# One graph layer on Trainium2: attention denominators made once per row and head, inverted as 125x16, spread by ScalarE and turned by TensorE

## The chip, the cores and the metric

The kernel runs on one core of a Trainium2 chip. The metric is device time in microseconds of one launch. A core has five engines with instruction streams of their own, which wait for each other by semaphores only: TensorE (PE) multiplies matrices, loads its weights (PEld) and writes banks of PSUM; VectorE (DVE) and ScalarE (ACT) work on on-chip tiles and banks; GpSimd (POOL) and SyncE (SP) issue transfers here. Each stream runs in order.

## The reference

6250 nodes with 256 features go through a graph attention over 100,000 edges, a linear attention with a feed-forward part, and a mixture of six experts. The change is in the linear attention, with 8 heads of 32 features:

```python
q = (x @ Wq + bq).reshape(Bq, Lq, NHEAD, D_HEAD)
k = (x @ Wk + bk).reshape(Bq, Lq, NHEAD, D_HEAD)
v = (x @ Wv + bv).reshape(Bq, Lq, NHEAD, D_HEAD)
q_phi = _phi(q)                      # where(x > 0, x + 1, exp(x))
k_phi = _phi(k)
kv = jnp.einsum('blhd,blhe->bhde', k_phi, v)
k_sum = k_phi.sum(axis=1)
z = 1.0 / (jnp.einsum('blhd,bhd->blh', q_phi, k_sum) + 1e-06)
out = jnp.einsum('blhd,bhde,blh->blhe', q_phi, kv, z)
out = out.reshape(Bq, Lq, D_MODEL) @ Wo + bo
x = _layernorm(x + out, ln1_g, ln1_b)
```

The denominator is one number for each row and head: 6250 x 8 of them.

## The kernel before

The program is a row of blocks with a barrier of all engines between them. The first block sorts the edges, makes the keys, values and their sums, and ends with the attention stage. The second gathers neighbours for the graph attention and runs the feed-forward part; the experts follow.

The attention stage works on 25 chunks of 250 rows, features on partitions: a tile of 128 x 500 holds features 0 to 127 of 250 rows and behind them features 128 to 255 of the same rows. Each engine runs its own body once per chunk c (`attention`); where TensorE's body handles chunk c it already turns and multiplies chunk c+1. The order is that in which the bodies are written. One chunk takes these steps:

- VectorE, `prepare` (L755): normalises the rows of chunk c+2 into `xs`, two instructions.
- TensorE, `xt` (L978): turns `xs` into a bank, four transposes. ScalarE, `attend_in` (L868): copies it out.
- TensorE, `q` (L988): multiplies by the query weights, four matmuls in two passes each (eight instructions, the "query block"). ScalarE, `attend_q` (L874, L876): exponential and Relu, two each. VectorE, `phi` (L731): joins them into `phiq`.
- TensorE, `numden` (L996, L997): the numerators, by a block-diagonal `kv_bd`, and the denominators, by a block-diagonal `ks_bd`. Each head's denominator comes out 32 times, once on each partition of the head, so that numerators and denominators have the same 128 x 500 shape.
- ScalarE, `denominators` (L882): adds 1e-6 and moves the denominators into `att`. VectorE, `divide`: a reciprocal of 128x500 (L736) and a product with the numerators (L738).
- TensorE, `o` (L1005): multiplies `att` by the output weights (eight instructions, the "output block").
- VectorE, `attend_sum`: adds the input rows (L743) and the bias (L259), takes statistics (L262, L267); ScalarE, `root` (L288, L290): the inverse deviation. One chunk later VectorE, `attend_norm` (L275, L281), writes the normalised rows, which SyncE stores.

## Time and profile before

| | us |
|---|---|
| median of 3 runs | 3004.45 (3000.95 to 3005.76) |
| the profiled execution | 3000.49 |
| its span | 2998.8 |
| attention stage, first preparation to last norm | 683.3 to 1012.7 |
| busy in that stage: TensorE, VectorE, ScalarE | 219.1, 235.2, 81.0 |
| TensorE's granted clock over the whole span | 0.855 |
| TensorE's granted clock in that stage | 0.76 |

Times are counted from the span's start. A granted clock of 1.0 is TensorE's 2.4 GHz, 0.5 is 1.2 GHz; a value between them in a longer stretch is a mixture of the two. In the rows, an instruction's idle time before it, in brackets, names what ended it. Busy time says nothing on which engine a stage waits for: that is read from the waits and from the order in time.

### The profile page before, as it was taken

The numbers are of one execution on the slowest core, as the hardware profiler recorded it, in microseconds if no ns is written. First come the engines' busy times: TensorE is split into PE (matmuls) and PEld (weight loads), VectorE is DVE, ScalarE is ACT, GpSimd is POOL, SyncE is SP. The second block draws the span as 40 slices with busy tenths as digits, with TensorE's granted clock in tenths as the row PEclk, the third lists the DMA queues.
The fourth block names the chain that finished last, engine by engine and source line by source line (L and its number), as shares of the span: only waits on it lengthen the run. The fifth ranks groups of instructions, "written<-read, shape, count | busy, mean of one in ns | idle before, by whom it ended". The sixth has DMA issues, their size and how long they took to land. (4 is left out here: it accounts for less than half of the span.)

```text
span 2998.8 us, 49394 instructions
## 1 busy us (share of the span) xinstructions
PE 2273.3 (76%) x11139; PEld 1893.5 (63%) x11139; DVE 1985.9 (66%) x6589; ACT 1373.9 (46%) x3902; POOL 1432.3 (48%) x1316
## 2 busy tenths in 40 slices
PE   0688502996666499989989999998999844399895
PEld 0344302995445387878878787887877733277774
DVE  7766549776777767777777777777777644144442
ACT  3344232002222266766667666766666644133332
POOL 1000001440000377777777777777777526634544
PEclk9999855557777689999989999999999866599998
DMA  3000395000000234333333333334343244335543
GB/s 121 18 28 27 107 342 158 6 6 18 21 20 20 62 107 109 106 109 105 105 108 105 109 106 108 106 105 108 105 109 102 82 140 111 88 74 81 83 81 51
DMA packets 168713, 266.65 MB, mean 89 GB/s; under 512 B 38123, under 2 KB 118076, under 8 KB 168452
## 3 DMA queue, kind: packets, MB, share of 16 engines
q0 software_dynamic: 80656, 164.96, 22.9%
q1 hardware_dynamic: 43538, 53.64, 6.0%
q10 hardware_dynamic: 44258, 45.55, 4.9%
q14 instruction: 217, 1.78, 0.2%
q8 instruction: 44, 0.72, 0.1%
HBM read 176.49 MB, written 88.72 MB: 88 GB/s over the span
## 5 line engine op out<-in xcount | busy, mean ns | idle before, releaser
L1090 POOL DMA_INDIRECT area<-wh_table,area x1040 | 1047.8, 1008 | 653.8 <-POOLq L419 337.0
L1317 PE MATMUL bank<-area 128*126 128x258 f32 x2080 | 538.5, 405 | 1.7 <-DVE acc_mem L1201 0.8
L1317 PEld LDWEIGHTS bank<-area 128*126 128x126 f32 x2080 | 397.9, 202 | 59.0 <-ACT area L1262 2.2
L1262 ACT ACTIVATE area<-area 128x126 f32<-128x126 f32 x1040 | 330.2, 388 | 131.0 <-issue 116.6
L1308 PEld LDWEIGHTS bank<-area 125*128 125x128 f32 x2080 | 279.8, 201 | 166.8 <-issue 130.1
L1119 DVE TENSOR_SCALAR area<-iota_row,area 128x126 f32<-128x126 f32 x1040 | 371.9, 361 | 17.4 <-DVE area L1112 3.8
L494 POOL DMA_INDIRECT sorted_slots<-area x28 | 81.9, 2927 | 587.6 <-issue 503.3
L1308 PE MATMUL bank<-area 125*128 125x2 f32 x2080 | 267.6, 251 | 117.5 <-DVE area L1191 117.2
L1253 ACT ACTIVATE area<-iota_row,area 128x126 f32<-128x126 f32 x1040 | 327.3, 389 | 0.1
L959 PE MATMUL bank<-area 128*106 128x128 f16 x784 | 176.0, 402 | 152.2 <-DVE area L687 152.2
L1239 ACT ACTIVATE area<-bank 125x512 f32<-125x512 f32 x260 | 155.1, 596 | 279.2 <-DVE area L1129 274.5
L959 PEld LDWEIGHTS bank<-area 128*106 128x106 f16 x784 | 175.6, 275 | 152.8 <-issue 152.8
L1772 POOL DMA_INDIRECT out_dram<-area x108 | 169.9, 1573 | 203.5 <-DMA out_dram<-area 107.9
L1201 DVE SCALAR_TENSOR_TENSOR acc_mem<-acc_mem,area,bank 125x258 f32 x260 | 125.5, 483 | 170.0 <-PE bank L1317 151.9
L1336 PE MATMUL bank<-area 128*128 128x250 f32 x800 | 207.5, 405 | 0.0
L1347 PE MATMUL bank<-area 128*125 128x256 f32 x800 | 197.1, 389 | 0.0
L1129 DVE TENSOR_REDUCE area<-bank 125x1 f32<-125x512 f32 x260 | 177.1, 681 | 28.4 <-PE bank L1299 28.4
L1299 PE MATMUL bank<-ident,area 128*126 128x128 f32 x1040 | 165.6, 284 | 11.0 <-DVE area L1119 11.0
L1480 POOL DMA_INDIRECT moe_rows<-area x100 | 120.8, 1208 | 92.4 <-ACT area L1628 53.4
L1336 PEld LDWEIGHTS bank<-area 128*128 128x128 f32 x800 | 153.5, 202 | 15.8
L1821 DVE SCALAR_TENSOR_TENSOR area<-bank,area 128x256 f32<-128x256 f32 x108 | 47.5, 480 | 172.3 <-PE bank L1918 148.8
L1299 PEld LDWEIGHTS bank<-ident,area 128*126 128x126 f32 x1040 | 135.6, 149 | 33.0 <-DVE area L1119 12.1
(317 smaller groups left out, 4012.1 us busy)
## 6 DMA issues: line engine op xcount, KB each, us to landing
moe_rows<-area ACTq DMA_DIRECT2D x2, 19932.0 KB, 93.3
area<-wh_table,area POOLq DMA_INDIRECT x1040
area<-moe_rows SPq DMA_DIRECT2D x54, 264.0 KB, 2.7
wh_table<-area SPq DMA_DIRECT2D x50, 126.0 KB
xn<-in_x_dram SPq DMA_DIRECT2D x25, 250.0 KB
x_rows<-area SPq DMA_DIRECT2D x25, 250.0 KB
area<-x_rows SPq DMA_DIRECT2D x25, 250.0 KB
out_dram<-xn SPq DMA_DIRECT2D x5, 1250.0 KB
```

Source lines behind the costliest of these rows:

```text
L959: last = T.matmul(bank[k % 2][0:HI, 0:2 * LO], oh_hi[k % 2][:, :, c], vl[k % 2][:, :, :, c].rearrange("p v l -> p (v l)"), start=(c == 0), ...
L1090: g.indirect_dma_start(out=gath[:, s % RG, t, :], out_offset=None, in_=table, in_offset=bass.IndirectOffsetOnAxis(ap=idx_tab[:, s * GT + t ...
L1119: ins = V.tensor_scalar(xm[:, b, t, :], iota_row[:, :], row_tab[:, bass.ds(at(s, GT, t), 1)], fdc[:, b, t:t + 1], ALU.is_equal, ALU.mult)
L1129: V.tensor_reduce(gmax[0:R, b:b + 1], bank[XT[j % 2]][0:R, :], AX.X, ALU.max).then_inc(d_m, 1)
L1253: last = A.activation(dist[:, b, t, :], iota_row[:, :], ACT.Abs, bias=row_tab[:, bass.ds(at(s, GT, t), 1)], scale=-1.0)
L1262: last = A.activation(sm[:, b, t, :], dist[:, b, t, :], ACT.Exp, bias=e4[:, b, t:t + 1], scale=-10000.0)
L1299: last = T.transpose(bank[XT[j % 2]][0:RW, t * L:(t + 1) * L], xm[:, b, t, :], ident[:, :])
L1308: last = T.matmul(bank[QE][:, 2 * t:2 * t + 2], hot[0:R, b, t * L:(t + 1) * L], frm[0:R, b, :], start=True, stop=True)
L1317: last = T.matmul(bank[US][0:RW, 0:WROW], sm[:, b, t, :], gath[:, j % RG, t, :], start=(t == 0), stop=(t == GT - 1))
L1336: last = T.matmul(bank[HB[p % 2]][:, i * CH:(i + 1) * CH], w_1[:, k, f * 128:(f + 1) * 128], x1T[:, k, :], start=(k == 0), stop=(k == 1))
L1347: last = T.matmul(bank[AB][0:R, r * D:(r + 1) * D], hT[:, f, r * R:(r + 1) * R], w_2[:, f, :], start=(f == 0), stop=(f == 7))
L1772: g.indirect_dma_start(out=out, out_offset=bass.IndirectOffsetOnAxis(ap=rowi[:, j % RB6, s, MW - 2:MW - 1], axis=0), in_=yo[:, j % 3, s, : ...
```

## The change

The denominators are made once per row and head. A matmul with `phiq` as its weights and a narrow `ks8` (8 columns, one per head) gives 125 rows x 8 heads; the two halves of the features accumulate, and the two halves of the rows stand side by side, 16 columns in a bank (`HEADS`). VectorE adds 1e-6 and inverts these 125x16 (`invert`). ScalarE spreads each inverse over 32 columns (`inverses`, 125x512 into `rec_row`). TensorE multiplies these by the unit matrix, which turns them into the features-on-partitions shape (`inverses`, into the bank that held the denominators). ScalarE copies the numerators to `att` (`numerators`), and VectorE multiplies the two (`divide`). On VectorE `phi` of the next chunk now stands between `invert` and `divide`. Elsewhere two semaphores are merged or dropped.

```diff
-        ks_bd = take(2, 128)
+        ks8 = take(2, 8)
+        den8, rec8 = take(2, 8), take(2, 8)
+        rec_row = take(2, 8, HD)
...
+                step(V.memset(ks8, 0.0))
                 for h in range(2):
                     V.tensor_tensor(kv_bd[:, h, :], bank[KV + h][:, 0:128], diag_mask, ALU.mult)
-                    last_i = V.tensor_scalar(ks_bd[:, h, :], diag_mask, bank[KV + h][:, 128:129], None, ALU.mult)
+                    last_i = V.tensor_scalar(ks8[:, h, 4 * h:4 * h + 4], diag_mask.rearrange("p (h e) -> p h e", h=4)[:, :, 0],
+                                             bank[KV + h][:, 128:129], None, ALU.mult)
...
+                def invert(c):
+                    dve.wait_ge(m_nd, at(c, 1, 1))
+                    wait(dve, m_rec, at(c))
+                    V.tensor_scalar(den8[0:R, :, :], bank[HEADS][0:R, 0:16].rearrange("p (r h) -> p r h", r=2), 1e-6, None, ALU.add).then_inc(m_den, 1)
+                    dve.wait_ge(m_den, at(c, 2, 1))
+                    V.reciprocal(rec8[0:R, :, :], den8[0:R, :, :]).then_inc(m_den, 1)
+
                 def divide(c):
-                    dve.wait_ge(m_nd, at(c, 1, 1))
-                    dve.wait_ge(m_den, at(c, 1, 1))
-                    V.reciprocal(att, att).then_inc(m_rec, 1)
                     dve.wait_ge(m_rec, at(c, 1, 1))
-                    V.tensor_tensor(att, att, bank[NUM][:, 0:2 * CH].rearrange("p (m n) -> p m n", m=2), ALU.mult).then_inc(m_att, 1)
+                    dve.wait_ge(m_num, at(c, 1, 1))
+                    V.tensor_tensor(att, att, bank[DEN][:, 0:2 * CH].rearrange("p (m n) -> p m n", m=2), ALU.mult).then_inc(m_att, 1)
...
                 def body(c, j, left):
-                    divide(c)
+                    invert(c)
                     if left > 0:
                         phi((c[0], 2, j + 1))
+                    divide(c)
...
-                def denominators(c):
+                def numerators(c):
                     act.wait_ge(m_nd, at(c, 1, 1))
                     wait(act, m_o, at(c))
-                    A.activation(att, bank[DEN][:, 0:2 * CH].rearrange("p (m n) -> p m n", m=2), ACT.Identity,
-                                 bias=small[:, :]).then_inc(m_den, 1)
+                    A.copy(att, bank[NUM][:, 0:2 * CH].rearrange("p (m n) -> p m n", m=2)).then_inc(m_num, 1)
+
+                def inverses(c):
+                    act.wait_ge(m_den, at(c, 2, 2))
+                    wait(act, m_rec, at(c))
+                    A.copy(rec_row[0:R, :, :, :], rec8[0:R, :, :].unsqueeze(3).to_broadcast([R, 2, 8, HD])).then_inc(m_inv, 1)
...
+                    for r in range(2):
+                        for m in range(2):
+                            T.matmul(bank[HEADS][0:R, 8 * r:8 * r + 8], phiq[:, m, r * R:(r + 1) * R], ks8[:, m, :], start=(m == 0), stop=(m == 1))
                     for m in range(2):
-                        T.matmul(bank[NUM][:, m * CH:(m + 1) * CH], kv_bd[:, m, :], phiq[:, m, :], start=True, stop=True)
-                        last = T.matmul(bank[DEN][:, m * CH:(m + 1) * CH], ks_bd[:, m, :], phiq[:, m, :], start=True, stop=True)
+                        last = T.matmul(bank[NUM][:, m * CH:(m + 1) * CH], kv_bd[:, m, :], phiq[:, m, :], start=True, stop=True)
                     last.then_inc(m_nd, 1)
+
+                def inverses(c):
+                    pe.wait_ge(m_inv, at(c, 1, 1))
+                    for m in range(2):
+                        for r in range(2):
+                            last = T.matmul(bank[DEN][:, m * CH + r * R:m * CH + (r + 1) * R],
+                                            rec_row[0:R, r, 4 * m:4 * m + 4, :].rearrange("p h e -> p (h e)"), ident[0:R, 0:R], start=True, stop=True)
+                    last.then_inc(m_rec, 1)
...
                         xt((c[0], 2, j + 1), 1 - j)
                         q((c[0], 2, j + 1), 1 - j)
+                    inverses(c)
                     o(c)
```

The order of instructions on VectorE in one body of the stage, before (a row has the line of its own kernel, the operation, the tile written and those read, and the shape written; `area` holds nearly all tiles):

```order
L736 RECIPROCAL area<-area 128x500
L738 TENSOR_TENSOR area<-area,bank 128x500
L731 SCALAR_TENSOR_TENSOR area<-area 128x500
L275 SCALAR_TENSOR_TENSOR area<-area 125x256 x2
L281 SCALAR_TENSOR_TENSOR area<-area 125x256 x2
L743 TENSOR_TENSOR area<-bank,area 125x512
L259 TENSOR_TENSOR area<-area 125x512
L262 BN_STATS area<-area 125x6 x2
L267 BN_AGGR area<-area 125x2 x2
L755 TENSOR_SCALAR area<-xn,mvs_mem,rstd_all 125x256 x2
```

and changed:

```order
L740 TENSOR_SCALAR area<-bank 125x16
L742 RECIPROCAL area<-area 125x16
L735 SCALAR_TENSOR_TENSOR area<-area 128x500
L747 TENSOR_TENSOR area<-area,bank 128x500
L277 SCALAR_TENSOR_TENSOR area<-area 125x256 x2
L283 SCALAR_TENSOR_TENSOR area<-area 125x256 x2
L752 TENSOR_TENSOR area<-bank,area 125x512
L261 TENSOR_TENSOR area<-area 125x512
L264 BN_STATS area<-area 125x6 x2
L269 BN_AGGR area<-area 125x2 x2
L764 TENSOR_SCALAR area<-xn,mvs_mem,rstd_all 125x256 x2
```

The reciprocal of 128x500 and the product stood ahead of phi (L731 before, L735 now); the addition and the reciprocal of 125x16 stand there now, and the product (L747) behind phi.

On TensorE, one body before:

```order
L996 MATMUL bank<-area 128x250
L997 MATMUL bank<-area 128x250
L996 MATMUL bank<-area 128x250
L997 MATMUL bank<-area 128x250
L978 MATMUL bank<-ident,area 128x125 x4
L988 MATMUL bank<-area 128x250 x4
L1005 MATMUL bank<-area 125x256 x4
```

and changed:

```order
L1012 MATMUL bank<-area 125x8 x4
L1014 MATMUL bank<-area 128x250 x2
L993 MATMUL bank<-ident,area 128x125 x4
L1003 MATMUL bank<-area 128x250 x4
L1021 MATMUL bank<-ident,area 128x125 x4
L1030 MATMUL bank<-area 125x256 x4
```

The output block (L1005 before, L1030 now) stood straight behind the query block (L988, L1003); the turn of the inverses (L1021) stands between them now. The four matmuls of the numerator step are two of 250 columns and four of 8 columns now.

On ScalarE, one body before:

```order
L882 ACTIVATE area<-bank,small 128x500
L868 COPY area<-bank 128x500
L874 ACTIVATE area<-bank,area 128x250 x2
L876 ACTIVATE area<-bank,area 128x250 x2
L288 ACTIVATE area<-area,eps 125x2
L290 ACTIVATE area<-area 125x2
```

and changed:

```order
L892 COPY area<-bank 128x500
L897 COPY area<-area 125x512
L878 COPY area<-bank 128x500
L884 ACTIVATE area<-bank,area 128x250 x2
L886 ACTIVATE area<-bank,area 128x250 x2
L290 ACTIVATE area<-area,eps 125x2
L292 ACTIVATE area<-area 125x2
```

The spread (L897) stands behind the copy of the numerators (L892) and ahead of the copy of the turned chunk (L868 before, L878 now).

## Rows read from the trace of the kernel before

**Rows 1.** Groups, 683.3 to 1012.7: operation, count | busy us, mean ns | idle before

```profile
L988 PE MATMUL bank<-area 128*128 128x250 f32 x200 | 89.2, 625 | 16.7 <-ACT area L868 16.7
L736 DVE RECIPROCAL area<-area 128x500 f32<-128x500 f32 x25 | 82.0, 3279 | 18.6 <-ACT area L882 18.6
```

**Rows 2.** Waits, 735 to 1000: us in total, times, longest us

```profile
ACT area L874 <- PE bank L988: 78.2, 21, 3.8
...
DVE area L731 <- ACT area L876: 48.9, 21, 2.7
```

**Rows 3.** Timeline of one chunk: start us, us, engine, line, operation [idle before]

```profile
853.60 0.68 DVE L731 SCALAR_TENSOR_TENSOR area<-area 128x500 f32<-128x500 f32 x1 [2.42 <-ACT area L876]
854.19 0.87 DVE L275 SCALAR_TENSOR_TENSOR area<-area 125x256 f32<-125x256 f32 x2
...
856.09 0.69 DVE L743 TENSOR_TENSOR area<-bank,area 125x512 f32<-125x512 f32 x1
...
858.86 0.74 DVE L755 TENSOR_SCALAR area<-xn,mvs_mem,rstd_all 125x256 f32 x2
...
859.65 0.65 PE L978 MATMUL bank<-ident,area 125*128 125x125 f32 x4 [3.37 <-DVE area L755]
860.03 3.28 DVE L736 RECIPROCAL area<-area 128x500 f32<-128x500 f32 x1 [0.43 <-ACT area L882]
860.35 0.58 ACT L868 COPY area<-bank 128x500 f32<-128x500 f32 x1 [0.42 <-PE bank L978]
...
860.97 3.70 PE L988 MATMUL bank<-area 128*128 128x250 f32 x8 [0.67 <-ACT area L868]
863.35 0.68 DVE L738 TENSOR_TENSOR area<-area,bank 128x500 f32<-128x500 f32 x1
...
864.47 3.15 PE L1005 MATMUL bank<-area 128*125 128x256 f32 x8
864.71 0.83 ACT L874 ACTIVATE area<-bank,area 128x250 f32<-128x250 f32 x2 [3.79 <-PE bank L988]
...
866.30 0.68 DVE L731 SCALAR_TENSOR_TENSOR area<-area 128x500 f32<-128x500 f32 x1 [2.27 <-ACT area L876]
```

**Rows 4.** Timeline, VectorE: the sum of chunks 0, 23 and 24

```profile
701.90 0.69 DVE L743 TENSOR_TENSOR area<-bank,area 125x512 f32<-125x512 f32 x1 [1.14 <-PE bank L1005]
...
996.48 0.69 DVE L743 TENSOR_TENSOR area<-bank,area 125x512 f32<-125x512 f32 x1
...
1008.16 0.69 DVE L743 TENSOR_TENSOR area<-bank,area 125x512 f32<-125x512 f32 x1 [2.16 <-PE bank L1005]
```

**Rows 5.** Timeline, TensorE: query and output blocks of other chunks

```profile
696.51 1.95 PE L988 MATMUL bank<-area 128*128 128x250 f32 x8 [0.67 <-ACT area L868]
...
699.88 1.99 PE L1005 MATMUL bank<-area 128*125 128x256 f32 x8 [1.41 <-DVE area L738]
...
1004.35 3.78 PE L1005 MATMUL bank<-area 128*125 128x256 f32 x8 [7.67 <-DVE area L738]
```

**Rows 6.** Half-microsecond stretches: length, busy by engine (count), PEclk, DMA share, GB/s

```profile
853.00:853.50 0.50, 0.50 (x3) 0.41 (x2) 0.00 (x0) 0.50 (x2) 0.00 (x0) 0.64 0.00 0
853.50:854.00 0.50, 0.50 (x4) 0.44 (x3) 0.40 (x1) 0.06 (x1) 0.00 (x0) 1.00 0.00 0
...
860.00:860.50 0.50, 0.31 (x3) 0.07 (x1) 0.47 (x1) 0.15 (x1) 0.00 (x0) 0.69 0.00 0
860.50:861.00 0.50, 0.03 (x1) 0.03 (x1) 0.50 (x1) 0.42 (x1) 0.00 (x0) 0.50 0.00 0
```

**Rows 7.** Next block: two lines (ns min/median/max, first, last), two timeline rows

```profile
L1173 DVE TENSOR_TENSOR area<-area,bank x260: 145/152/327, 1045.6 to 2396.5; 128x4 f32<-128x4 f32 x130
...
L1239 ACT ACTIVATE area<-bank x260: 583/597/598, 1034.1 to 2390.6; 125x512 f32<-125x512 f32 x130
...
1047.13 1.84 PE L1308 MATMUL bank<-area 125*128 125x2 f32 x8 [4.20 <-DVE area L1191]
...
1055.69 0.95 PE L1308 MATMUL bank<-area 125*128 125x2 f32 x8
```

More of the change, by code:

```diff
@@ L317, in gps_kernel @@
         vrow = take(TILES).bitcast(I32)
-        XB, QB, NUM, DEN, OUT = 0, 1, 3, 4, 5
+        XB, QB, HEADS, NUM, DEN, OUT = 0, 1, 2, 3, 4, 5
         KV = 6
@@ L339, in gps_kernel @@
         var_ready = sem("var_ready")
-        lnv_ready = sem("lnv_ready")
         rstd_ready = sem("rstd_ready")
@@ L361, in gps_kernel @@
         tab_pe = sem("tab_pe")
-        tab_ready = sem("tab_ready")
         gcmp_ready = sem("gcmp_ready")
@@ L377, in gps_kernel @@
         m_rec = sem("m_rec")
+        m_inv = sem("m_inv")
+        m_num = sem("m_num")
         m_o = sem("m_o")
@@ L609, in statistics @@
                     dve.wait_ge(w_ready, 1)
-                    dve.wait_ge(rstd_ready, 1)
+                    dve.wait_ge(rstd_ready, 2)
                 scan(0)
@@ L782, in _ @@
                 step(V.tensor_scalar(vrow, vint, 13, None, ALU.logical_shift_right))
-                V.tensor_scalar(row_tab, vrow, -1.0, None, ALU.add).then_inc(tab_ready, 1)
+                V.tensor_scalar(row_tab, vrow, -1.0, None, ALU.add)
             @block.scalar
@@ L830, in _ @@
                         act.wait_ge(var_ready, 1)
-                        A.activation(rstd_all[:, :], mvs[:, :, 1], ACT.Ln, bias=eps[0:R, :]).then_inc(lnv_ready, 1)
-                        act.wait_ge(lnv_ready, 1)
+                        A.activation(rstd_all[:, :], mvs[:, :, 1], ACT.Ln, bias=eps[0:R, :]).then_inc(rstd_ready, 1)
+                        act.wait_ge(rstd_ready, 1)
                         A.activation(rstd_all[:, :], rstd_all[:, :], ACT.Exp, scale=-0.5).then_inc(rstd_ready, 1)
@@ L889, in body @@
                 def body(c, j, left):
-                    denominators(c)
+                    numerators(c)
+                    inverses(c)
                     if left > 0:
@@ L1018, in body @@
                         q((c[0], 2, j + 1), 1 - j)
+                    inverses(c)
                     o(c)
@@ L1022, in _ @@
                 pe.wait_ge(shift_done, 1)
-                pe.wait_ge(m_den, NC)
                 pe.wait_ge(m_att, NC)
```

## The prediction

> **What bounds the kernel now.** The change touches only the attention stage, one stretch from 683.3 to 1012.7 us, 329.4 us of a span of 2998.8. VectorE, TensorE and ScalarE work in it alone, and the block after it starts only when it has ended, so a microsecond won or lost here is one of the whole. I read the groups of the stage first: the 25 reciprocals, one per chunk of 250 rows, fill 82.0 us of VectorE, 3.28 us each, which makes them look like the thing to remove; the query matmuls (L988) come beside them with 89.2 us [rows 1]. Then the waits, to see which of the two ends last: ScalarE waits 78.2 us in 21 chunks for the query matmuls, and VectorE then waits 48.9 us for ScalarE before phi (L731) [rows 2]. An engine that waits 2.3 us per chunk right behind its reciprocal is not held by the reciprocal.
>
> The timeline of one chunk shows the ring that does hold it [rows 3]. Phi of chunk c+1 starts at 853.60; 0.59 later the norm of chunk c-1 begins (854.19) and at 856.09 the sum of chunk c; the sum, its statistics and the preparation of chunk c+2 are done at 858.86 + 0.74 = 859.60, 3.51 us after the sum began. TensorE, idle for 3.37 us, turns that chunk (859.65), ScalarE copies it out (860.35, so 0.75 after the preparation), TensorE multiplies by the query weights (860.97 to 864.67, 3.70 us), ScalarE applies its four functions and phi follows at 866.30, 1.63 after the query matmuls. That is 2.49 + 3.51 + 0.75 + 0.62 + 3.70 + 1.63 = 12.70 us. The reciprocal (860.03) and the product behind it (863.35 to 864.03) lie beside the query block, and VectorE then waits 2.27 us. The output matmuls (864.47 to 867.62) are also beside the ring: TensorE starts them while ScalarE works, and the sum, 2.49 after phi, finds them done. Over the stage the sum comes every (996.48 - 701.90) / 23 = 12.81 us [rows 4].
>
> The query block runs at the low clock. It costs 1.95 us in one early chunk and 3.70 here, and the output block 1.99 or 3.78 [rows 3, 5]. The clock rises at 853.0 to 853.5, after query and output matmuls have run without a gap, and falls at 860.0 to 860.5, after the idle stretch ahead of the turn [rows 6].
>
> **The change part by part.** *VectorE loses the large reciprocal, 3.28 us a chunk.* It lies beside the query block on TensorE, so the path gains nothing; the time reappears as a longer wait for phi's inputs.
>
> *VectorE gains an addition and a reciprocal of 125x16.* No row has these shapes. An addition of 128x4 out of a bank takes 0.15 [rows 7]; the large reciprocal costs 3.28 / 500 = 6.6 ns per element, so 16 of them are 0.10 beside a fixed part of at most 0.15. With the two handoffs I take 0.40 for both, bounds 0.3 and 0.6. They wait for the new matmuls of chunk c (done long before) and stand behind the preparation on VectorE, ahead of phi, which is not due.
>
> *ScalarE gains the spread, 125x512, ahead of the copy of the next chunk.* A 125x512 instruction takes 0.597 [rows 7]; I take 0.57, bounds 0.45 and 0.62. What is queued behind it on ScalarE is that copy, and TensorE's query block waits for the copy. From the end of the preparation the copy now starts after 0.40 + 0.05 + 0.57 + 0.03 = 1.05 us, where it started after 0.75: **0.30 a chunk on the ring**, or nothing where the turn itself runs at the low clock and takes longer. The old bias addition out of the denominators' bank becomes a plain copy of the numerators; copies of that size take 0.58 [rows 3], and it is behind nobody.
>
> *TensorE's numerator step* drops two matmuls of 250 columns and gets four of 8 columns, each in two passes with 125 weight columns. The nearest rows are eight instructions of 2 columns with 128 weight columns: 0.95 at one clock, 1.84 at the other [rows 7], against some 0.9 to 1.7 for the four instructions removed, which are as long as half a query block [rows 3, 5]. That is 0.1 to 0.2 more, beside 3.5 us in which VectorE sums and prepares: nothing on the path; its cover gone, it would cost those 0.2.
>
> *TensorE gains the turn of the inverses*, eight instructions of 125 columns, 0.95 to 1.84 by the same rows, queued behind the query block and ahead of the output block. The product waits for it, but VectorE reaches the product only 1.63 + 0.59 = 2.22 us after the query block; the turn is hidden up to there. Without that cover it would cost its whole length.
>
> *The order on VectorE.* This is the costly part. Before, the product stood ahead of phi, inside a wait, and the output block started straight behind the query block. Now it stands behind phi, because it needs TensorE's turned inverses and those follow the query block. So the output block, until now beside the ring, is in it: phi 0.59, product 0.68 with 0.05 to TensorE, output block, 0.03 to the sum. Before there were 2.49 us from phi to the sum; the norm of chunk c-1 (1.90), which filled them, now runs beside the output block. TensorE stands idle for about a microsecond more ahead of the output block and for less ahead of the turn.
>
> The new ring: 0.59 + 0.73 + output + 0.03 + 3.51 + 1.05 + 0.62 + query + 1.63 = **8.16 us + output + query**. Both at the high clock: 8.16 + 1.99 + 1.95 = 12.10. Both at the low clock, with a slower turn (0.14): 15.78. One of each: 8.16 + 1.99 + 3.70 = 13.85 or 8.16 + 3.78 + 1.95 = 13.89. I take one of each. Before, the clock rises and falls about once a chunk: it comes back after a continuous stretch of query and output work and goes in the idle one. After, the work is spread over the same length with two idle stretches, so a rise and a fall per chunk is the nearest reading, and it hits one of the two blocks. Since the early turn and some handoffs overlap I use 13.8.
>
> The sum: 23 intervals x (13.8 - 12.81) = +22.8. At the head the first sum comes later by the product and the output block behind phi: +1.6 (phi would start at 700.1, the product at 700.7, the output block at 701.5 and the sum at 703.5 instead of 701.90). At the tail the last sum follows 11.68 us behind the one before [rows 4]; then 2.6 + 0.58 + 0.55 for ScalarE's queue, 0.6 spread, 1.9 turn, 0.7 product, 3.8 output make about 10.9: -0.8. Together **+23.6 us**. Against the profiled execution (3000.5, of which 2998.8 is span) this gives 3024.1. The median of the runs, 3004.45, is 4 above it, so the middle of the answer lies between 3024 and 3028; I name 3024.
>
> **The rivals.** *A, the forecast: one of the two blocks slow.* Periods of 13.2 to 14.1 us, +10 to +30.
>
> *B, both blocks fast: faster than before.* The mechanism is the clock. The idle stretch that brings it down today is the 3.4 us ahead of the turn plus the copy; after the change it is about 2 us, since the numerator step now follows the output block directly, and the turn of the inverses fills part of the other gap. If the clock stays up for both blocks the ring is 12.10 us: 23 x (12.10 - 12.81) + 0.8 = -15.5, so 2985. It decides from the point at which output and query blocks together take less than 12.81 - 8.16 = 4.65 us. For it: less idle time in one piece. Against it: the turn is short (0.65) and between the numerator step and the query block some 3 us still hold little else, the stretch in which the clock falls today [rows 3, 6]. The Trainium skill (TensorE: Matmul & The Clock Gate, Part 1, "What's actually happening") says that the throttled state is the default and that activity releases it; by that rule work spread more evenly speaks for this rival, with the same 2985. The trace agrees as far as both edges of the clock follow work and idleness [rows 6].
>
> *C, about as before.* The clock is up in part of the query block and the small steps come at their low bounds (addition, reciprocal and spread 0.3 us shorter, so the copy is not delayed): a ring of 12.6 to 13.2, -4 to +10.
>
> *D, both blocks slow.* The new gap between query and output block keeps the clock down: 15.78, +69. Against it: query block and turned inverses still follow each other without a gap, and after such a stretch the clock rises today [rows 6].
>
> *E, the change does what its cut promises.* If VectorE's 3.28 us were in the ring, 25 x 2.9 = 72 us would go, 2928. The wait of 2.27 us behind each reciprocal [rows 3] excludes this but for chunks with a fast query block, where the reciprocal ends about level with it; that gain is already in B.
>
> **How the numbers follow.** A 0.64, B 0.09, C 0.18, D 0.08, E 0.01. A measurement of this kernel can tell about 0.2%, 6 us, from no change. C lies within that but for its upper end, to which I give 0.04; A lies above it. Slower: A 0.64 + D 0.08 + 0.04 of C = 0.76. Same: 0.14. Faster: B 0.09 + E 0.01 = 0.10. The range leaves out B, E and D (0.18) and takes in A, with 4 us for the spread of the runs and for the bounds of the spread and the small steps, and the upper half of C: 3004 to 3042.
>
> **What the profile will show.** The reciprocal's group falls from 82 us to some 5, and VectorE's wait for ScalarE at phi grows from 2.3 to about 5 us a chunk. The output block starts behind the product, about 1.4 us after phi, instead of ahead of phi; the sum waits for it. The copy of the turned chunk waits for the spread. The period of the sum is 13.2 to 14.1, with one of the two blocks near 3.7 in most chunks. I am wrong if both stand near 2 us in most chunks (B) or the spread is so short that the copy starts within 0.75 of the preparation and the period is near 12.8 (C). Everything after the stage should be shifted and otherwise unchanged.

## The result, and the profile after

| | before | after |
|---|---|---|
| median of 10 runs each, us | 3002.6 (2995.15 to 3007.86) | 3026.8 (3023.6 to 3031.97) |
| ratio, 95% interval | | 1.0085 (1.0073 to 1.0096) |
| span of the profiled execution | 2998.8 | 3031.7 |
| first preparation to the next block's table load | 333.8 | 358.2 |
| first preparation to first sum | 18.55 | 22.56 |
| period of the sum, mean of 23 | 12.81 | 13.73 |
| last sum behind the one before | 11.68 | 10.84 |

The changed kernel is 24.2 us slower by the medians, and its attention stage is 24.4 longer. The two profiled spans are 32.9 apart; the other 8.5 lies behind the stage, where the kernels have the same code. That remainder took between 1980.9 and 1990.0 us in the profiled executions of all kernels below, so no part of it is put down to the change.

The groups of the stage, 683 to 1045, which answer to [rows 1] (busy us, mean ns | idle before):

```profile
L1003 PE MATMUL bank<-area 128*128 128x250 f32 x200 | 85.7, 604 | 19.5 <-ACT area L878 19.5
...
L1030 PE MATMUL bank<-area 128*125 128x256 f32 x200 | 55.8, 427 | 38.5 <-DVE area L747 38.5
...
L1021 PE MATMUL bank<-ident,area 125*128 125x125 f32 x200 | 41.1, 374 | 2.5 <-ACT area L897 2.5
...
L993 PE MATMUL bank<-ident,area 125*128 125x125 f32 x100 | 24.2, 388 | 40.7 <-DVE area L764 40.7
...
L897 ACT COPY area<-area 125x512 f32<-125x512 f32 x25 | 15.4, 618 | 2.6 <-DVE area L742 1.6
...
L742 DVE RECIPROCAL area<-area 125x16 f32<-125x16 f32 x25 | 6.3, 254 | 0.9
...
L740 DVE TENSOR_SCALAR area<-bank 125x16 f32<-125x16 f32 x25 | 4.2, 170 | 3.8 <-PE bank L1014 2.6 <-issue 0.2
```

The reciprocal's 82.0 us are 6.3, and 4.2 for the addition. Nothing on TensorE became shorter by it: the query matmuls stand at 604 ns where they stood at 625. The waits, 735 to 1020, which answer to [rows 2] (us in total, times, longest):

```profile
DVE area L735 <- ACT area L886: 133.3, 21, 6.8
...
ACT area L884 <- PE bank L1003: 73.1, 21, 3.8
...
PE bank L1030 <- DVE area L747: 32.5, 21, 2.1
...
DVE area L752 <- PE bank L1030: 10.8, 21, 2.1
```

VectorE's wait ahead of phi (L735 <- L886) went from 48.9 to 133.3 us in 21 chunks: the time that VectorE no longer spends on the inverse and, ahead of phi, on the product is spent waiting. Two waits are new: the output block for the product (L1030 <- L747) and the sum for the output block (L752 <- L1030). One chunk in order of time, which answers to [rows 3]:

```profile
852.98 0.68 DVE L735 SCALAR_TENSOR_TENSOR area<-area 128x500 f32<-128x500 f32 x1 [4.76 <-ACT area L886]
853.58 0.67 DVE L747 TENSOR_TENSOR area<-area,bank 128x500 f32<-128x500 f32 x1
...
854.37 1.99 PE L1030 MATMUL bank<-area 128*125 128x256 f32 x8 [2.13 <-DVE area L747]
...
856.40 0.69 DVE L752 TENSOR_TENSOR area<-bank,area 125x512 f32<-125x512 f32 x1 [0.45 <-PE bank L1030]
...
859.05 0.74 DVE L764 TENSOR_SCALAR area<-xn,mvs_mem,rstd_all 125x256 f32 x2
...
859.84 0.65 PE L993 MATMUL bank<-ident,area 125*128 125x125 f32 x4 [1.76 <-DVE area L764]
859.91 0.18 DVE L740 TENSOR_SCALAR area<-bank 125x16 f32<-125x16 f32 x1
860.12 0.25 DVE L742 RECIPROCAL area<-area 125x16 f32<-125x16 f32 x1
860.41 0.62 ACT L897 COPY area<-area 125x512 f32<-125x512 f32 x1
860.93 0.57 ACT L878 COPY area<-bank 128x500 f32<-128x500 f32 x1
...
861.56 3.33 PE L1003 MATMUL bank<-area 128*128 128x250 f32 x8 [1.07 <-ACT area L878]
...
866.51 0.68 DVE L735 SCALAR_TENSOR_TENSOR area<-area 128x500 f32<-128x500 f32 x1 [6.13 <-ACT area L886]
...
867.90 3.60 PE L1030 MATMUL bank<-area 128*125 128x256 f32 x8 [2.13 <-DVE area L747]
```

From phi to phi there are 0.60 to the product, 0.79 to the output block, 1.99 for it, 0.04 to the sum, 3.39 to the end of the preparation (859.05 + 0.74), 1.14 to the copy, 0.63 to the query block, 3.33 for it and 1.62 to phi: 13.53 us. The output block, which lay beside the ring, stands in it. The next one, at 867.90, takes 3.60.

The same parts as means of the 23 rounds between the sum of chunk 0 and that of chunk 23, each worked out from the timeline:

| part of a round, us | before | after |
|---|---|---|
| phi to sum | 2.49 | 3.55 |
| sum to the end of the preparation | 3.41 | 3.36 |
| end of the preparation to the copy | 1.02 | 1.17 |
| copy to query block | 0.63 | 0.63 |
| query block | 3.64 | 3.40 |
| query block to phi | 1.62 | 1.62 |
| together | 12.81 | 13.73 |

Of the 0.92 us that a round is longer, 1.06 come between phi and sum, where the output block (2.13 in these rounds) now stands, and 0.15 ahead of the copy; the query block gives back 0.24.

The granted clock at its edges (columns as in [rows 6]; PEclk is the third number from the end):

```profile
860.50:861.00 0.50, 0.00 (x0) 0.00 (x0) 0.00 (x0) 0.50 (x2) 0.00 (x0) 0.97 0.00 0
861.00:861.50 0.50, 0.00 (x0) 0.00 (x0) 0.00 (x0) 0.50 (x2) 0.00 (x0) 0.50 0.00 0
...
864.50:865.00 0.50, 0.50 (x5) 0.47 (x4) 0.00 (x0) 0.07 (x1) 0.00 (x0) 1.00 0.00 0
867.50:868.00 0.50, 0.10 (x1) 0.10 (x1) 0.50 (x2) 0.00 (x0) 0.00 (x0) 0.80 0.00 0
```

It falls to the 1.2 GHz level at 861.0, after an idle stretch, a turn of 0.65 us and another idle stretch; it is back at 2.4 GHz at 864.5, near the end of the query block; and it falls again between 867.5 and 868.0, where the next output block starts after 2.13 us without work. The first sum and the last two (period and tail by [rows 4]):

```profile
706.13 0.69 DVE L752 TENSOR_TENSOR area<-bank,area 125x512 f32<-125x512 f32 x1 [3.08 <-PE bank L1030]
...
1021.91 0.69 DVE L752 TENSOR_TENSOR area<-bank,area 125x512 f32<-125x512 f32 x1 [0.38 <-PE bank L1030]
...
1032.75 0.69 DVE L752 TENSOR_TENSOR area<-bank,area 125x512 f32<-125x512 f32 x1 [2.16 <-PE bank L1030]
```

### The profile page after: what moved, and what is told of

Read it like the earlier page. It is cut to its first block and busy times, and to the rows that moved or that the text cites. A ratio compares the mean times of both kernels' runs of the same rounds, so it can differ in the third digit from the quotient of the medians.

```text
span 3031.7 us, 50128 instructions
## 1 busy us (share of the span) xinstructions
PE 2313.6 (76%) x11439; PEld 1940.4 (64%) x11439; DVE 1901.2 (63%) x6615; ACT 1385.2 (46%) x3927; POOL 1434.0 (47%) x1316
```

## The experiments

In the table, the period is the time from the sum of chunk 0 to that of chunk 23, over 23; a block's time runs from the start of its first matmul to the end of its eighth, as a mean over 25 chunks, and in brackets is how many of the 25 were under 2.1 us. "Rest" is the period less the two blocks as they were in the 23 rounds of the period alone, without those of the head and the end; there the blocks of the changed kernel are 3.40 and 2.13. Times are medians of 4 to 10 runs. Each kernel was timed beside the kernel before on the same chip, which had medians of 2999.4 to 3004.3 there, and the ratio is to that.

| kernel | us | ratio (95%) | period | query | output | rest | stage |
|---|---|---|---|---|---|---|---|
| before | 3002.6 | 1 | 12.81 | 3.57 (1) | 2.43 (8) | | 333.8 |
| after | 3026.8 | 1.0085 (1.0073 to 1.0096) | 13.73 | 3.43 (1) | 2.23 (21) | 8.20 | 358.2 |
| b_short_rec | 2995.1 | 0.9983 (0.9974 to 0.9993) | 12.77 | 3.64 (0) | 2.52 (5) | | 329.7 |
| b_product_late | 3009.8 | 1.0025 (1.0015 to 1.0036) | 13.24 | 2.16 (22) | 3.40 (0) | 7.82 | 348.0 |
| a_product_early | 3017.2 | 1.0057 (1.0040 to 1.0074) | 13.46 | 3.59 (1) | 2.12 (23) | | 349.9 |
| a_spread_late | 3024.4 | 1.0076 (1.0059 to 1.0093) | 13.68 | 3.12 (8) | 2.68 (14) | 7.99 | 357.3 |
| a_stale | 2998.2 | 0.9994 (0.9981 to 1.0008) | 12.83 | 3.65 (0) | 2.49 (8) | | 332.4 |
| a_busy | 3022.6 | 1.0085 (1.0065 to 1.0105) | 13.50 | 2.02 (24) | 3.19 (3) | 8.37 | 353.3 |
| a_busy_both | 2991.6 | 0.9953 (0.9937 to 0.9969) | 11.97 | 2.08 (23) | 2.06 (24) | 8.03 | 319.4 |
| b_busy | 2956.9 | 0.9857 (0.9841 to 0.9874) | 10.90 | 2.02 (24) | 2.06 (24) | | 291.5 |
| b_early | 2965.3 | 0.9884 (0.9867 to 0.9900) | 11.14 | 2.71 (11) | 2.45 (17) | | 294.0 |
| b_early_root | 2944.9 | 0.9809 (0.9793 to 0.9825) | 10.30 | 2.02 (24) | 2.81 (11) | | 276.5 |
| a_early_root | 2946.0 | 0.9810 (0.9794 to 0.9826) | 10.19 | 2.09 (23) | 2.45 (18) | | 274.9 |
| b_early_lnexp | 2874.5 | 0.9572 (0.9556 to 0.9588) | 7.41 | 2.09 (23) | 2.00 (24) | | 203.1 |

Names with a are edits of the changed kernel, names with b of the kernel before.

### The reciprocal alone: b_short_rec

```diff
-                    V.reciprocal(att, att).then_inc(m_rec, 1)
+                    V.reciprocal(junk[0:R, :], att[0:R, 0, 0:16]).then_inc(m_rec, 1)
...
-                                 bias=small[:, :]).then_inc(m_den, 1)
+                                 bias=small[:, :], scale=1e-12).then_inc(m_den, 1)
```

> The kernel before, with VectorE's reciprocal cut from 128x500 to 125x16 and written to a tile that nobody reads; the denominators are scaled by 1e-12 and multiplied instead of divided by, so the inversion is left out. Nothing else moves. Theory (the reciprocal lies beside the query block, outside the ring): the period of the sum stays at 12.8 us, VectorE's wait ahead of phi grows from 2.3 to about 5.4 us, and the time stays within 6 us of the kernel before (2997 to 3003). Rival (VectorE is the bound of the stage): 3.0 us less in each of 25 chunks, about 2928.

Its wait ahead of phi, 735 to 1000:

```profile
DVE area L732 <- ACT area L877: 107.3, 20, 5.8
```

The edit leaves the division out. 3 us of reciprocal are gone from each chunk, the period is 12.77 beside 12.81, and the wait is 5.4 a chunk where it was 2.3. The 4.1 us that the stage is shorter are 23 x 0.04 and 3.2 at the end, behind the last chunk, where no next query block covers the reciprocal (tail 8.46 beside 11.68). The large reciprocal was off the ring.

### The order alone: b_product_late

```diff
+                def product(c):
                     dve.wait_ge(m_rec, at(c, 1, 1))
                     V.tensor_tensor(att, att, bank[NUM][:, 0:2 * CH].rearrange("p (m n) -> p m n", m=2), ALU.mult).then_inc(m_att, 1)
...
                     if left > 0:
                         phi((c[0], 2, j + 1))
+                    product(c)
```

> The kernel before, with one thing of the change alone: VectorE does the product behind phi instead of ahead of it. The large reciprocal, the denominators and all work of TensorE and ScalarE stay as before. Theory (it is the output block in the ring that costs): phi 0.59 + product and handoff 0.73 + output + 0.03 + 3.51 + 0.75 + 0.62 + query + 1.63 = 7.86 + output + query; with one of the two blocks slow, 13.5 us a chunk against 12.8, so 10 to 22 us more than before (3013 to 3025). Rival (the added turn of the inverses, the thin matmuls or the spread cost the time, the order of product and phi doesn't): no change.

Timeline, TensorE's query (L991) and output block (L1008) of one chunk:

```profile
868.13 1.95 PE L991 MATMUL bank<-area 128*128 128x250 f32 x8 [0.67 <-ACT area L871]
...
873.09 3.23 PE L1008 MATMUL bank<-area 128*125 128x256 f32 x8 [3.02 <-DVE area L740]
```

The product behind phi lengthens the profiled stage by 14.2 us of the 24.4, and the time by 9.2 of the 24.2 (its profiled execution, 3013.49, is the slowest of its ten). That is less than expected, 3009.8 for 3013 to 3025. The rest is 7.82, close to the forecast's ring without the spread, 8.16 - 0.30 = 7.86; the two blocks fell short, with 2.03 + 3.39 in these rounds where one block at 1.95 and one at 3.70 or more was expected. The slow block is the other one, too: with only the place of the product changed the query block became fast (2.16, it was 3.57) and the output block slow (3.40).

### The added work alone: a_stale

```diff
-                    dve.wait_ge(m_rec, at(c, 1, 1))
+                    wait(dve, m_rec, at(c))
...
                     invert(c)
+                    divide(c)
                     if left > 0:
                         phi((c[0], 2, j + 1))
-                    divide(c)
...
-                    inverses(c)
                     o(c)
+                    inverses(c)
```

> The changed kernel with all its work, but the product uses the inverses of the chunk before (so the division of each chunk by its own denominators is left out): VectorE does the product ahead of phi, TensorE starts the output block straight behind the query block as in the kernel before, and turns the inverses behind the output block. Theory (the output block in the ring is the cost, the added work isn't): the ring is that of before with the copy's delay, 12.8 to 13.1 us, so 0 to 8 us above the kernel before (3000 to 3009) and some 18 us below the changed one. Rival (the added matmuls, spread and small steps cost it): stays near the changed kernel, 3020 to 3027.

TensorE's output block and the phi that follows it, in one chunk:

```profile
852.36 2.72 PE L1030 MATMUL bank<-area 128*125 128x256 f32 x8
...
854.18 0.68 DVE L735 SCALAR_TENSOR_TENSOR area<-area 128x500 f32<-128x500 f32 x1 [5.83 <-ACT area L886]
```

The edit divides each chunk by the denominators of the one before. The narrow matmuls, the inverse, the spread and the turn are all there, and the period (12.83) and the time are those of the kernel before (ratio 0.9994, with 1 inside the interval). With the output block back ahead of phi the loss is gone. By themselves the added instructions cost nothing that can be measured: 0.02 us a round, and around the rounds the first sum comes 1.5 us later and the last 3.4 sooner behind the one before, as it does without the large reciprocal in b_short_rec (3.2).

### The two edits that shorten the handoffs: a_product_early and a_spread_late

```diff
                     invert(c)
+                    divide(c)
                     if left > 0:
                         phi((c[0], 2, j + 1))
-                    divide(c)
```

> The changed kernel, with VectorE's product ahead of phi again; TensorE's order is unchanged, so the product still waits for the turn of the inverses behind the query block. Theory: the turn ends 1.65 us after the query block in the changed kernel (mean block length), the product then 0.7 later, at about 2.4, and phi stands behind it at 2.4 instead of 1.6: the output block starts 0.6 earlier than in the changed kernel, phi and the norm end 0.7 later, and the sum comes at the later of the two, as before the edit within 0.4 us. So 0 to 9 us less than the changed kernel (3018 to 3027). Rival (it is the place of the product alone): the whole 24 us come back, 3003.

The product ahead of phi waits for the turn of the inverses, and phi waits with it; the output block starts 0.6 us earlier for that. The period falls by 0.27, to 13.46, with 20.53 instead of 22.56 us ahead of the first sum, and the stage by 8.3 us. The time, 3017.2, is just below the 3018 to 3027 expected. So taking the product ahead of phi gives back about a third of the loss; the other two thirds stay as long as the output block must follow the turned inverses. These shares do not add up across kernels: the product's place is worth 14.2 us of the stage put into the kernel before and 8.3 taken out of the changed one, as the times of the two blocks change with each edit.

```diff
                     numerators(c)
-                    inverses(c)
                     if left > 0:
                         attend_in((c[0], 2, j + 1), 1 - j)
+                    inverses(c)
+                    if left > 0:
                         attend_q((c[0], 2, j + 1), 1 - j)
```

> The changed kernel, with ScalarE's spread behind the copy of the turned chunk instead of ahead of it; the output is the reference's. Theory: the copy then starts 0.75 us after the preparation where the turn is fast, 0.39 less than the 1.14 of the changed kernel, and at 1.19 as before where the turn is slow; most turns are slow. So 0 to 6 us less than the changed kernel (3021 to 3027). Rival (ScalarE's added work ahead of the copy is the larger part of the loss): 15 to 24 us less, 3003 to 3012.

With the spread behind the copy the period is 13.68 beside 13.73. The copy starts 0.96 us after the preparation instead of 1.17, so the rest fell by 0.21, but the two blocks together took 0.16 more in these rounds, 5.69 beside 5.54. The stage is 0.9 us shorter.

### The clock: a_busy, a_busy_both and b_busy

```diff
+                def busy(n):
+                    for i in range(n):
+                        T.matmul(bank[KV][:, 0:250], kv_bd[:, 0, :], xnT[:, 0, 0, :], start=True, stop=True)
```

The fillers write a bank that nobody reads at that point. a_busy and a_busy_both have `busy(3)` behind the numerator step; a_busy_both has a second `busy(3)` between the turn of the inverses and the output block; b_busy is the kernel before with `busy(6)` behind the numerator step.

> The changed kernel, with three more matmuls of 250 columns per chunk (six instructions) behind the numerator step. Theory: the clock stays up through the query block; with both blocks fast the ring is 12.10 us, so about 40 us less than the changed kernel and 15 less than the one before (2980 to 2992). Rival (the rest of the idle time is enough to bring the clock down): 3020 to 3030.

Groups of TensorE in the stage (busy us, mean ns | idle before):

```profile
L1030 PE MATMUL bank<-area 128*125 128x256 f32 x200 | 79.8, 570 | 51.3 <-DVE area L747 51.3
L1003 PE MATMUL bank<-area 128*128 128x250 f32 x200 | 50.6, 397 | 21.4 <-ACT area L878 21.4
```

This missed. The query block is fast in 24 of 25 chunks, as expected, but the output block became slow in 22: 570 ns a matmul where it had 427. Filling the idle stretch ahead of the query block left the one ahead of the output block, 2.13 us, and the clock was low behind that. One slow block went, and another came. The fillers also had a price: in 5 of the 23 rounds they took 2.0 to 2.6 us instead of 1.43 and were still running when the preparation had ended, so that the turn started 1.7 to 2.2 us after it instead of 0.06. That is 0.4 us a round of the rest of 8.37.

> The changed kernel with three more matmuls behind the numerator step and three more between the turn of the inverses and the output block, so that neither idle stretch of TensorE stays empty. Theory: with one stretch filled the slow block only changed places; with both filled query and output block run at 1.95 and 1.99 in most chunks, and the ring is 12.0 to 12.2 us: 12 to 20 us less than the kernel before (2980 to 2990). Rival (the clock falls all the same, or the filler itself delays the output block): 13.4 us a chunk, 3015 to 3025.

The same two groups:

```profile
L1003 PE MATMUL bank<-area 128*128 128x250 f32 x200 | 52.0, 405 | 22.7 <-ACT area L878 22.7
L1030 PE MATMUL bank<-area 128*125 128x256 f32 x200 | 51.5, 402 | 20.8 <-DVE area L747 20.8
```

With work in both stretches both blocks are fast, and the ring is 11.97 us. That is rival B's ring (12.10), 12.7 us ahead of the kernel before by the medians and 1.6 above the 2980 to 2990 expected; without the fillers the clock does not stay up. Whether this gain is the change's or the clock's is told by the next run.

> The kernel before, with six more matmuls of 250 columns per chunk (twelve instructions, into a bank that nobody reads any more) behind the numerator step, where TensorE is idle for 3.4 us. Theory (the query block is slow because of that idle stretch): the clock stays up, the query block takes 1.95 us in most chunks and the ring 2.49 + 3.51 + 0.75 + 0.62 + 1.95 + 1.63 = 10.95, so about 40 us less than before, 2955 to 2970. Rival (the clock doesn't follow this): the query block stays at 3.70, and the added work costs 0 to 20 us.

Fillers (L1016) and query block (L988) of one chunk:

```profile
856.50 2.69 PE L1016 MATMUL bank<-area 128*128 128x250 f32 x12
...
860.45 1.95 PE L988 MATMUL bank<-area 128*128 128x250 f32 x8 [0.67 <-ACT area L868]
```

In the kernel before one idle stretch decides. Its query block falls from 3.57 to 2.02 and the period by 1.91, which is 23 x 1.91 = 43.9 us; with 1.6 lost ahead of the first sum the stage is 42.3 shorter. In the 23 rounds 1.69 of it is the query block (3.64 to 1.95) and 0.23 the earlier copy behind a fast turn (1.02 to 0.79). The Trainium skill (TensorE: Matmul & The Clock Gate, Part 1, "What's actually happening") says that the throttled state is the default and that activity releases it. These three runs agree: with matmuls whose results nobody uses the blocks that follow them take 1.95 and 1.99 us, as they do at a granted clock of 1.0.

b_busy and a_busy_both are also the two orders with both blocks fast: 1.95 and 1.99 us in the rounds of either, with six added matmuls a chunk in each. The period is 10.90 in the order of before and 11.97 in the changed one, so the change costs 1.07 us a round there, beside 0.92 without fillers. The low clock is not what makes the changed kernel slower, then; the path is, and the gain of a_busy_both over the kernel before is the clock's.

### The ring itself: b_early, b_early_root, a_early_root, b_early_lnexp

The ring held 3.5 us of sum, bias, statistics and preparation on VectorE ahead of TensorE's turn. b_early puts the preparation straight behind phi, with the residual made into a tile of its own first:

```diff
+                def residual(c, j):
+                    dve.wait_ge(m_xs, at(c, 1, 1))
+                    V.tensor_tensor(res[0:R, :, :], xs[0:R, j, :, :], bias_o[0:R, :].unsqueeze(1).to_broadcast([R, 2, D]), ALU.add).then_inc(w_ready, 1)
...
                         phi((c[0], 2, j + 1))
+                    if left > 1:
+                        prepare((c[0], 2, j + 2), j)
...
-                    if left > 1:
-                        prepare((c[0], 2, j + 2), j)
+                    if left > 0:
+                        residual((c[0], 2, j + 1), 1 - j)
```

> The kernel before, with the ring opened: VectorE prepares chunk c+2 straight behind phi, ahead of the norm and the sum, instead of behind them. The bias is added to the rows of the next chunk behind the statistics, as the sum would otherwise need a third buffer; the number of instructions and the output stay the same. Theory: turn, copy and query block of a chunk no longer wait for the sum; what is left is VectorE's own work, 3.31 + 0.68 + 0.60 + 0.74 + 1.90 + 0.72 + 1.0 + 0.3 + 0.72 = 10.0 us with the reciprocal now in it, so about 65 us less than before, 2935 to 2950. Rival (the ring is not what the stage waits for): no change.

The turn (L988), ScalarE's inverse deviation (L290) and copy (L878), and the query block (L998):

```profile
811.84 0.59 PE L988 MATMUL bank<-ident,area 125*128 125x125 f32 x4
...
814.39 0.30 ACT L290 ACTIVATE area<-area,eps 125x2 f32<-125x2 f32 x1 [5.10 <-DVE area L269]
...
815.38 0.57 ACT L878 COPY area<-bank 128x500 f32<-128x500 f32 x1
...
816.00 1.95 PE L998 MATMUL bank<-area 128*128 128x250 f32 x8 [3.57 <-ACT area L878]
```

Faster than before, but 15 us above the upper end of what was expected. The turned chunk was ready at 811.84 + 0.59 = 812.43 and ScalarE copied it at 815.38: the copy stood in ScalarE's queue behind the inverse deviation (814.39), which waits for the statistics, and the denominators. b_early_root takes that out of the way:

```diff
+                    denominators(c)
+                    if not isinstance(c[0], int) or at(c) > 0:
+                        root(act, (c[0], 2, j - 1), 0)
+                    if left > 0:
...
-                    root(act, c, 0)
```

(`denominators` stood first in the body; it now follows the copy of the next chunk.) a_early_root is the same two edits on the changed kernel.

> b_early, with ScalarE's order changed: the copy of the turned chunk comes first, then the denominators, then the inverse deviation of the chunk before, then the exponentials. In b_early the copy stands behind the inverse deviation on ScalarE and so still waits for VectorE's statistics; the query block is late by 3 us. Theory: with that wait gone VectorE's own work is the bound, 10.0 to 10.4 us a chunk with the reciprocal in it: 55 to 65 us less than before, 2937 to 2947. Rival (the query block isn't what VectorE waits for in b_early): 2960 to 2967 as b_early.

> The changed kernel with the same two edits: VectorE prepares chunk c+2 ahead of the norm and the sum, and ScalarE copies the turned chunk first. Theory: the output block stays in the ring, now by TensorE's order: phi 0.59 + product 0.73 + output 1.99 + numerator step 2.0 + turn 0.65 + copy 0.65 + query 1.95 + 1.63 = 10.2 us with a fast clock and up to 12 without: 2940 to 2985, no faster than b_early_root although VectorE has 3 us a chunk less to do. Rival (once the ring is open VectorE's work decides, and the small reciprocal pays): 8 us a chunk, 2890 to 2900.

The period is 10.30 and 10.19, the times 2944.9 and 2946.0: the two forms of the denominators are level, in a ring 2.5 us shorter than before. In the timeline of b_early_root VectorE inverts from 810.03 to 813.31, the product follows at 813.34 and phi at 813.93, 1.0 us after ScalarE had made its inputs ready (812.94):

```profile
810.03 3.28 DVE L738 RECIPROCAL area<-area 128x500 f32<-128x500 f32 x1
...
813.34 0.68 DVE L740 TENSOR_TENSOR area<-area,bank 128x500 f32<-128x500 f32 x1
813.93 0.67 DVE L733 SCALAR_TENSOR_TENSOR area<-area 128x500 f32<-128x500 f32 x1
```

Here the large reciprocal is in the ring at last, though VectorE still idles 1.1 us a chunk; b_early_lnexp, below, tests it. In a_early_root it is gone, and the output block stands in its place: phi at 855.43, the output block at 856.83, the numerator step behind it at 858.65, then the turn at 860.37 and the copy at 861.00.

```profile
855.43 0.68 DVE L737 SCALAR_TENSOR_TENSOR area<-area 128x500 f32<-128x500 f32 x1 [3.52 <-ACT area L896]
...
856.83 1.99 PE L1043 MATMUL bank<-area 128*125 128x256 f32 x8 [2.13 <-DVE area L749]
...
861.00 0.58 ACT L888 COPY area<-bank 128x500 f32<-128x500 f32 x1 [5.60 <-PE bank L1006]
```

b_early_lnexp keeps the order of b_early_root, with the product ahead of phi, and makes the inverse on ScalarE, as the exponential of minus the logarithm:

```diff
-                    V.reciprocal(att, att).then_inc(m_rec, 1)
...
-                    A.activation(att, bank[DEN][:, 0:2 * CH].rearrange("p (m n) -> p m n", m=2), ACT.Identity,
-                                 bias=small[:, :]).then_inc(m_den, 1)
+                    A.activation(att, bank[DEN][:, 0:2 * CH].rearrange("p (m n) -> p m n", m=2), ACT.Ln,
+                                 bias=small[:, :]).then_inc(m_rec, 1)
+                    act.wait_ge(m_rec, at(c, 1, 1))
+                    A.activation(att, att, ACT.Exp, scale=-1.0).then_inc(m_den, 1)
```

> b_early_root, with the inverse made by ScalarE instead of VectorE: the logarithm of the denominators, then the exponential of its negative, both 128x500; VectorE's reciprocal goes and no step is added to VectorE or TensorE. Theory: with the ring open and the product still ahead of phi the freed 3.3 us of VectorE count: VectorE has 6.7 us a chunk, TensorE's ring is 0.6 + 0.1 + numerator step 1.9 + turn 0.65 + copy 0.65 + query 1.95 + 1.63 = 7.5, so 7.5 to 8.7 us a chunk, 95 to 125 us less than before (2875 to 2905). Rival (VectorE's reciprocal is not the bound there either): 10 us as b_early_root, 2940.

One chunk, from phi to phi:

```profile
791.89 0.68 DVE L733 SCALAR_TENSOR_TENSOR area<-area 128x500 f32<-128x500 f32 x1 [1.16 <-ACT area L885]
...
795.05 0.58 ACT L877 COPY area<-bank 128x500 f32<-128x500 f32 x1 [3.19 <-PE bank L992]
...
795.52 0.68 ACT L891 ACTIVATE area<-bank,small 128x500 f32<-128x500 f32 x1
...
795.68 1.95 PE L1002 MATMUL bank<-area 128*128 128x250 f32 x8 [0.67 <-ACT area L877]
...
796.24 0.62 ACT L894 ACTIVATE area<-area 128x500 f32<-128x500 f32 x1
...
798.22 1.99 PE L1019 MATMUL bank<-area 128*125 128x256 f32 x8 [0.59 <-DVE area L738]
...
799.25 0.68 DVE L733 SCALAR_TENSOR_TENSOR area<-area 128x500 f32<-128x500 f32 x1 [1.16 <-ACT area L885]
```

Logarithm and exponential take 0.68 and 0.62 us on an engine that had the time, both blocks run at the high clock without fillers (query 23, output 24 of 25), and the ring is 7.36 us in this chunk, with a period of 7.41 where b_early_root had 10.30. Without the large reciprocal 2.89 of its 3.28 us are won, so it was in that ring. The stage is 203.1 us instead of 333.8; at 2874.5 this beats both kernels (ratio to before 0.9572, 0.9556 to 0.9588).

## Why the prediction came out as it did

3024 was forecast and 3026.8 measured, by the mechanism that was forecast. Its terms came out unequally, though.

- **The reciprocal is off the ring: shown.** b_short_rec removes it alone and changes the period by 0.04. The wait ahead of phi grew more than said: 6.3 us a chunk (133.3 / 21), where "about 5" stood. The small steps took 0.46 (859.91 to 860.37), near the 0.40 of the sum. The forecast of the wait left out that the product (0.68) leaves the place ahead of phi together with the reciprocal, and with them the wait for the denominators (L736 <- L882, 0.43 in [rows 3]): 2.3 + 3.28 + 0.68 + 0.43 - 0.46 = 6.2.
- **The output block enters the ring: shown.** a_stale has all the added work and not this, and is level with the kernel before; b_product_late has little else, and loses. With the clock up in both orders the change still costs 1.07 us a round (b_busy 10.90, a_busy_both 11.97).
- **The ring, 8.16 + output + query: held, with errors that cancel.** The rest is 8.20 in the changed kernel. Sum to end of preparation took 3.36 instead of 3.51, the copy came after 1.17 instead of 1.05, and phi to sum without the output block is 1.42 instead of 1.35. Period 13.73, where 13.8 was used, so 23 x 0.92 = +21.2 for +22.8.
- **One of two blocks slow: held, and which one was left open.** It was the query block alone in 21 chunks, the output block alone in one and both in three, at the head and the end (means 3.43 and 2.23). In b_product_late and a_busy it is the output block. That idle stretches of TensorE bring the slow block is shown by the fillers. Their length alone does not say which block it is, as 2.13 us stand ahead of a fast output block (854.37) and of a slow one (867.90); why it is this block in this kernel and that one in that is not settled.
- **The spread delays the copy by 0.30: mis-sized.** The copy comes 1.17 us after the preparation as a mean, against the 1.05 of the sum, but before it came after 1.02 and not the 0.75 of the one chunk read: the delay is 0.15, and taking the spread out of the way gave back 0.21. The turn is mostly slow in both kernels (388 ns a matmul in the changed one), which the prediction had named as the case in which the delay is nothing.
- **The head, +1.6: this step failed.** It was +4.0 (22.56 for 18.55). The step took the query and output blocks there at their times of the kernel before. The second query block, at 1.95 us in [rows 5], took 3.70, which put phi at 701.79 instead of 700.1, and the first output block took 2.98 instead of 1.99. That is 1.7 + 1.0, less the 0.2 by which this execution's first preparation began later (683.57 for 683.35), near the 2.4 that were missing. Why the clock was low in that query block, and not before, is not shown.
- **The tail, -0.8: held,** 10.84 for 11.68. The terms as listed make 10.73, not quite the 10.9 that was used; the steps came in the order that was forecast.
- **Rival B** was ruled out by the run, and a_busy_both shows what it would have needed: work in both idle stretches. Its gain is that of a fast query block, which the order of before has with fillers too (10.90). **Rival E** falls with b_short_rec, **C** with the period of 13.73, **D** with the 21 fast output blocks.

The sum of the parts is +4.0 + 21.2 - 0.8 = +24.4. The ring's term came out 1.6 us smaller than forecast and the head's 2.4 larger, so that the total agrees better than its terms do is luck.

## What to carry to other kernels

Follow one round of the loop through all engines before shortening the busiest instruction: an engine that waits right behind it gains nothing from its end. When a change lets an engine wait for a later result, look for what it takes with it out of the shade, here the output block. A ring of short handoffs is shortened by starting its next round earlier (the preparation behind phi), and only then does it show which instruction is worth replacing.

## What the runs showed of the hardware

- Filling one of two idle stretches of TensorE moved the low clock from one block to the other: a_busy has query 2.02 and output 3.19, the changed kernel 3.43 and 2.23. Filling both brought 1.76 us a chunk (13.73 to 11.97), filling one 0.23. In the kernel before, with one idle stretch, filling it brought 1.91 (12.81 to 10.90).
- The clock stayed up without any filler once the ring was short: in b_early_lnexp, with about the matmuls of the kernel before in 7.41 us a chunk instead of 12.81, 23 query and 24 output blocks of 25 were fast. The gain is of two kinds. Of the 5.40 us by which the period fell, 1.69 are the query block (3.64 to 1.95 in the rounds of the period) and the rest a shorter path; the output block is off the ring in both.
